# The prior-bias stage and the first query/key/value projection put into one stage, with the low parts of the weights made by GpSimd

## The edit

The two stages become one. Before its loop, the 32 keys of query tile 0 are counted. Then come four turns, one a batch, each of 24 groups of projection matmuls: in groups 0 to 10 three keys each (two in group 10) of query tile 2b+1 are counted ahead of the group, in groups 12 to 22 those of tile 2b+2. The last turn has no second tile to count. VectorE compares keys six ahead of TensorE's count within a half turn. ScalarE makes one dense or sparse part for a batch in each of groups 4 to 11 and 16 to 23. GpSimd makes the low parts of the three weights, which VectorE made before, adds the parts, and issues the stores of the bias, which SyncE issued before; it no longer issues the loads of x, which SyncE does now. The first chunk of the next batch is split into high and low parts in group 18 of the turn before it.
Bias and its parts are double-buffered where they had four buffers, and the mask is loaded a tile at a time. `prior_block` goes; `projection_block` stays for the second attention layer.

```diff
-def prior_block(nc, io, bias_d):
+def prior_projection_block(nc, io, bias_d, q_d, k_d, v_d):
+    NST = 4
+    NBANK = 4
+    LEAD = 6
+    EACH = 3
+    stages = ["q", "k", "v"]
+    groups = [(n, j) for n in stages for j in range(4)]
+    body = [(s, n, j) for s in range(2) for n, j in groups]
+    GT = len(body)
+    with_hi = [g for g, (_, n, _) in enumerate(body) if n != "v"]
+    NHI = len(with_hi)
+    SECOND, SECOND_CHUNK, NEXT = GT // 4, GT // 2, 3 * GT // 4
+    bias_col = {"q": 2, "k": 3}
+    FLOOR, LOGS, LOGGED, PARTS = (1, 13), (2, 14), (3, 15), (4, 16)
+    TP = 2 * B
+    def source(b, s):
+        return io["xT"][:, bass.ds(b * S + s * CH, CH)].rearrange("(k p) n -> p k n", p=P)
+    def counts(g, ahead, last):
+        k = 1 - g // SECOND_CHUNK
+        if last and k == 0:
+            return []
+        n = EACH * (g % SECOND_CHUNK)
+        first, end = (n + ahead if n else 0), n + EACH + ahead
+        return [(k, j) for j in range(min(first, NSPARSE), min(end, NSPARSE))]
...
+            @block.gpsimd
+            def _(pool):
+                for sem in chunk_done + stored + [part_ready]:
+                    pool.sem_inc(sem, ONE)
+                pool.sem_inc(same_used, NSAME)
+                pool.sem_inc(count_used, 2)
+                pool.sem_inc(bias_ready, 2)
+                pool.sem_inc(primed, 1)
+                for n, name in enumerate(stages):
+                    pool.wait_ge(w_hi_done, n + 1)
+                    pool.sem_inc(passed)
+                    pool.tensor_tensor(w_lo[name][:, :, :], w_in[n % 2][:, :, :],
+                                       w_hi[name][:, :, :].bitcast(F32), ALU.subtract).then_inc(w_lo_done, 1)
+                with pool.Fori(0, B) as it:
+                    for n in range(TP):
+                        k, b = n // B, n % B
+                        pool.wait_ge(part_ready, it * (2 * TP) + (2 * (n + 1) + ONE))
+                        pool.sem_inc(passed)
+                        if n >= 2:
+                            pool.wait_ge(bias_stored[n % 2], it * (16 * B) + 16 * (n // 2))
+                            pool.sem_inc(passed)
+                        pool.tensor_tensor(bias[:, n % 2, :], sparse_part[:, n % 2, :], dense_part[:, n % 2, :],
+                                           ALU.add).then_inc(bias_ready, 1)
+                        pool.wait_ge(bias_ready, it * TP + (n + 1 + 2))
+                        pool.sem_inc(passed)
+                        pool.dma_start(bias_d[b, bass.ds(it * (2 * P) + k * P, P), :], bias[:, n % 2, :])\
+                            .then_inc(bias_stored[n % 2], 16)
+                    for i in range(2):
+                        pool.wait_ge(bias_stored[i], it * (16 * B) + 16 * B)
+                        pool.sem_inc(passed)
...
+                for n, name in enumerate(stages):
+                    if n == 2:
+                        sp.wait_ge(w_lo_done, 1)
+                        sp.sem_inc(passed)
+                    sp.dma_start(w_in[n % 2][:, :, :], io["aW" + name].rearrange("(k p) n -> p k n", p=P))\
+                        .then_inc(w_loaded[n % 2], 16)
+                    if n < 2:
+                        sp.dma_start(x_in[n][:, :, :], source(0, n)).then_inc(x_loaded[n], 16)
...
+                def turn(b, last=False):
+                    for k in range(2):
+                        if k == 1:
+                            sp.wait_ge(off_ready, b * 2 + 1)
+                            sp.sem_inc(passed)
+                        sp.dma_start(mask_w[k][:, :], io["prior_mask"][bass.ds(b * (2 * P) + k * P, P), :])\
+                            .then_inc(mask_loaded[k], 16)
...
+                        if g in (2, SECOND + 2) and not last:
+                            half = g // SECOND
+                            sp.wait_ge(x_lo_done[half], b + 1)
+                            sp.sem_inc(passed)
+                            sp.dma_start(x_in[half][:, :, :], source(b + 1, half)).then_inc(x_loaded[half], 16)
+                with sp.Fori(0, B - 1) as b:
+                    turn(b)
+                turn(B - 1, True)
...
+                def split(b, s):
+                    act.wait_ge(x_loaded[s], b * 16 + 16)
+                    act.wait_ge(chunk_done[s], b + ONE)
+                    for k in range(KT):
+                        act.activation(x_hi[s][:, k, :], x_in[s][:, k, :], ACT.Identity,
+                                       bias=cols[:, 0, k:k + 1]).then_inc(x_hi_done, 1)
+                def part(it, k, n):
+                    b, is_sparse = n // 2, n % 2
+                    i = (k * B + b) % 2
+                    if is_sparse:
+                        if b == 0:
+                            act.wait_ge(logs_ready, it * 2 + (k + 1))
+                        act.activation(sparse_part[:, i, :], logs[:, k, :], ACT.Copy, scale=sparse[:, b:b + 1])\
                             .then_inc(part_ready, 1)
-                        if b == 0:
-                            act.wait_ge(sparse_ready, t + 1)
-                        act.activation(sparse_part[:, b, :], lnc[:, t % 2, :], ACT.Copy, scale=sparse[:, b:b + 1])\
-                            .then_inc(part_ready, 1)
+                        return
+                    if b == 0:
+                        act.wait_ge(off_ready, it * 2 + (k + 1))
+                    act.wait_ge(bias_ready, it * TP + (k * B + b + 1))
+                    act.activation(dense_part[:, i, :], off[:, :], ACT.Copy, scale=dense_lam[:, b:b + 1])\
+                        .then_inc(part_ready, 1)
+                def turn(b, last=False):
+                    for g, (s, name, j) in enumerate(body):
+                        if g == SECOND:
+                            split(b, 1)
+                        if g == NEXT and not last:
+                            split(b + 1, 0)
+                        if name != "v":
+                            act.wait_ge(stored[g % NST], b * (32 * GT // NST) + (32 * (g // NST) + ONE))
+                            act.wait_ge(group_done, b * GT + (g + 1))
+                            act.activation(st_hi[g % NST][:, :], bank[g % NBANK][:, :], ACT.Identity,
+                                           bias=cols[:, bias_col[name], j:j + 1]).then_inc(hi_done, 1)
+                        for k in range(2):
+                            if g == LOGS[k]:
+                                act.wait_ge(floor_ready, b * 2 + (k + 1))
+                                act.activation(logs[:, k, :], logs[:, k, :], ACT.Ln).then_inc(ln_ready, 1)
+                            if 0 <= g - PARTS[k] < 2 * B:
+                                part(b, k, g - PARTS[k])
+                split(0, 0)
+                with act.Fori(0, B - 1) as b:
+                    turn(b)
+                turn(B - 1, True)
...
+                def compare(it, k, j):
+                    n = k * NSPARSE + j
+                    dve.wait_ge(same_used, it * (2 * NSPARSE) + (n + 1))
+                    dve.tensor_scalar(same[:, n % NSAME, :], iota16[:, :], key_t[:, k, j:j + 1], None,
+                                      ALU.is_equal).then_inc(same_ready, 1)
...
+                def floor(it, k):
+                    dve.wait_ge(same_used, it * (2 * NSPARSE) + (NSPARSE * (k + 1) + NSAME))
+                    dve.wait_ge(part_ready, it * (2 * TP) + ONE)
+                    dve.tensor_scalar(logs[:, k, :], count[k][:, :], 0.5, None, ALU.max).then_inc(floor_ready, 1)
+                    dve.tensor_scalar(pen[:, :], count[k][:, :], 0.5, MASKED, ALU.is_lt, ALU.mult)\
                         .then_inc(count_used, 1)
-                    if t > 0:
-                        dve.wait_ge(part_ready, 2 * B * t)
-                    dve.tensor_scalar(off[:, :], mask_u[:, t, :], 1.0, 1.0 / SCALE,
+                def dense(it, k):
+                    dve.wait_ge(mask_loaded[k], it * 16 + 16)
+                    dve.wait_ge(part_ready, it * (2 * TP) + (k * TP + ONE))
+                    dve.tensor_scalar(off[:, :], mask_w[k][:, :].bitcast(U8), 1.0, 1.0 / SCALE,
                                       ALU.subtract, ALU.mult).then_inc(off_ready, 1)
-                    dve.wait_ge(ln_ready, t + 1)
-                    dve.wait_ge(count_used, t + 1)
-                    dve.scalar_tensor_tensor(out=lnc[:, w, :], in0=lnc[:, w, :], scalar=1.0 / SCALE,
-                                             in1=pen[:, w, :], op0=ALU.mult, op1=ALU.add)\
-                        .then_inc(sparse_ready, 1)
-
-            @block.gpsimd
-            def _(pool):
-
-                for t in range(NQ):
-                    if t > 0:
-                        pool.wait_ge(stored, 16 * B * t)
-                    for b in range(B):
-                        pool.wait_ge(part_ready, 2 * (t * B + b + 1))
-                        pool.tensor_tensor(bias[:, b, :], sparse_part[:, b, :], dense_part[:, b, :], ALU.add)\
-                            .then_inc(bias_ready, 1)
+                def logged(it, k):
```

(190 more changed lines are left out.)

35 lines of the change are left out of this document (10 added, 25 removed).

## The computation

```python
Q, K, V = (proj(Wq, bq), proj(Wk, bk), proj(Wv, bv))     # x @ W.T + b, 16 heads of 32
lam = LAMBDA_MAX * jnp.exp(-ALPHA * u_prev.reshape(Bb))
use_sparse = lam >= SPARSE_THRESHOLD
prior_bias = jnp.where(prior_mask[:Ss, :Ss], 0.0, -1.0)
bias = lam[:, None, None, None] * prior_bias[None, None]
dense_out = softmax(scores + bias) @ V
...
idx = prior_indices[:Ss]                                  # 32 named keys for each query
sparse_out = softmax over the valid named keys alone, duplicates counted
out = jnp.where(use_sparse[:, None, None, None], sparse_out, dense_out)
```

## Baseline

| what | us |
|---|---|
| median of 3 runs (4332.41 to 4348.3) | 4336.5 |
| the profiled execution | 4337.25 |
| its span | 4335.6 |
| PE busy | 3831.1 (88%) |
| DVE busy | 3024.0 (70%) |
| ACT busy | 2559.3 (59%) |
| POOL busy | 936.6 (22%) |

### One profiled run, no edit

How to read it: one execution, slowest core, us unless ns; L and a number is a source line. 1 busy time by engine, 2 the same in 40 slices (tenths; PEclk the granted TensorE clock), 3 DMA queues, 4 the chain that set the end, 5 groups by cost and what they waited for, 6 DMA issues and landing times. The chain is left out here.

```text
span 4335.6 us, 105204 instructions
## 1 busy us (share of the span) xinstructions
PE 3831.1 (88%) x33858; PEld 2873.9 (66%) x33868; DVE 3024.0 (70%) x5614; ACT 2559.3 (59%) x4629; POOL 936.6 (22%) x1363
## 2 busy tenths in 40 slices
PE   6569989999999996999699989989999997885995
PEld 2257767777777774777466666666666665663784
DVE  8823279899899993222688878878888886676324
ACT  2422168788788882222577777767777775443231
POOL 2400000000000000000444444444445441000245
PEclk9789989999999998999799999999999998997997
DMA  1255465546456433333899999999999996433469
GB/s 71 87 180 181 148 171 148 144 132 162 123 148 158 129 97 132 128 134 113 270 322 322 330 295 327 324 325 295 331 328 326 323 329 210 132 122 124 144 212 334
DMA packets 381725, 900.52 MB, mean 208 GB/s; under 512 B 68738, under 2 KB 138114, under 8 KB 381058
## 3 DMA queue, kind: packets, MB, share of 16 engines
q1 hardware_dynamic: 310242, 601.76, 42.9%
q0 software_dynamic: 69216, 288.93, 21.7%
q10 hardware_dynamic: 1728, 3.15, 0.2%
HBM read 503.99 MB, written 389.60 MB: 206 GB/s over the span
## 5 line engine op out<-in xcount | busy, mean ns | idle before, releaser
L1147 DVE CUSTOM_DVE_ANT_0 ab_scores<-ab_scores,ab_added 128x1024 f32<-128x1024 f32 x512 | 630.0, 1231 | 269.3 <-PE ab_scores L1227 224.4
L617 DVE CUSTOM_DVE_ANT_0 aa_scores<-aa_scores,aa_added 128x1024 f32<-128x1024 f32 x512 | 628.8, 1228 | 104.0 <-PE aa_scores L680 100.3
L584 ACT ACTIVATE aa_prob<-aa_scores,aa_negmax 128x1024 f32<-128x1024 f32 x512 | 570.8, 1115 | 144.4 <-DVE aa_negmax L617 137.3
L1084 ACT ACTIVATE ab_prob<-ab_scores,ab_negmax 128x1024 f32<-128x1024 f32 x512 | 570.8, 1115 | 119.3 <-DVE ab_negmax L1147 110.1
L1207 PE MATMUL ab_bank<-ab_ident,ab_prob 128*128 128x128 f32 x4096 | 624.5, 276 | 11.1 <-DVE ab_u_sb L1134 2.4
L1207 PEld LDWEIGHTS ab_bank<-ab_ident,ab_prob 128*128 128x128 f32 x4096 | 502.6, 141 | 132.5 <-DVE ab_u_sb L1134 33.3
L1215 PE MATMUL ab_bank<-ab_r,ab_q 128*128 128x384 f32 (+2 forms) x1152 | 520.7, 461 | 78.0 <-DVE ab_r L1116 22.5
L691 PE MATMUL aa_bank<-aa_ident,aa_prob 128*128 128x128 f32 x4096 | 535.9, 274 | 0.8 <-DVE aa_probT L634 0.8
L691 PEld LDWEIGHTS aa_bank<-aa_ident,aa_prob 128*128 128x128 f32 x4096 | 482.3, 141 | 72.3 <-issue 2.0
L932 POOL DMA_DIRECT2D ab_added<-position_scores x512 | 274.4, 536 | 719.2 <-DMA position_scores<-ab_u_sb 563.3
L680 PE MATMUL aa_scores<-aa_k,aa_q 128*128 128x512 f32 x1024 | 373.9, 446 | 38.0 <-issue 14.9
(11 more groups left out here) (269 smaller groups left out, 6381.7 us busy)
## 6 DMA issues: line engine op xcount, KB each, us to landing
position_scores<-ab_u_sb SPq DMA_DIRECT2D x512, 132.0 KB, 5.6
aa_added<-prior_bias SPq DMA_DIRECT2D x128, 512.0 KB, 3.8
ab_added<-position_scores POOLq DMA_DIRECT2D x128, 512.0 KB, 7.9
position_scores<-ab_u_sb SPq DMA_DIRECT2D x512, 116.0 KB, 4.7
ab_added<-position_scores POOLq DMA_DIRECT2D x128, 448.0 KB, 5.9
position_scores<-ab_u_sb SPq DMA_DIRECT2D x512, 100.0 KB, 4.2
ab_added<-position_scores POOLq DMA_DIRECT2D x128, 384.0 KB, 5.5
position_scores<-ab_u_sb SPq DMA_DIRECT2D x512, 84.0 KB, 3.7
```

Source lines behind the costliest of these rows:

```text
L584: act.activation(prob[u % NP][:, :], scores[u % 2][:, :], ACT.Exp, bias=negmax[:, u % 4:u % 4 + 1], scale=-1.0, accum_out=den[:, tt % 2, h ...
L617: dve.tensor_tensor_reduce(out=dst[:, :], in0=dst[:, :], in1=added[tt % NADD][:, :], scale=-SCALE, scalar=3e38, op0=ALU.add, op1=ALU.min, ...
L1084: act.activation(prob[u % NP][:, :], scores[u % 2][:, :], ACT.Exp, bias=negmax[:, u % 4:u % 4 + 1], scale=-1.0, accum_out=den[:, tt % 2, h ...
L1147: dve.tensor_tensor_reduce(out=dst[:, :], in0=dst[:, :], in1=added[u % NADD][:, :], scale=-SCALE, scalar=3e38, op0=ALU.add, op1=ALU.min, a ...
```

## Expected

TensorE was taken to bound the merged stage: start at 40 us, 289 projection, 96 counts, 8 back, 17 borders, 3 end, near 437 instead of 540, 103 us saved, perhaps 115; forecast 4,230 us, range 4,205 to 4,262.

## Timing with the edit

The edit saved 2.8% of the run time.

| what | before | after |
|---|---|---|
| median us (4 runs each) | 4340.3 (4332.4 to 4348.3) | 4215.8 (4211.8 to 4219.5) |
| profiled execution | 4337.25 | 4216.03 |
| its span | 4335.6 | 4214.2 |
| first projection matmul at | 250.9 | 39.5 |
| last matmul of the projection at | 537.8 | 414.8 |

The ratio is 0.9719, with a 95% interval of 0.9706 to 0.9733: 124.5 us less by the medians. In the two profiled executions 119.7 us of it are gone when the attention starts; the unchanged rest took 3784.0 and 3782.3 us.

What follows compares the result with a forecast made beforehand.

Steps and rivals of the forecast that it cites:

- That TensorE would set the pace, and VectorE follow: Merged stage, per half turn: TensorE needs 50 us (36 projection, 14 counts), VectorE 38 us, so VectorE keeps up.
- the price of a comparison, 677 ns: Prior stage: 256 comparisons at 677 ns put at 156 us; in the merged stage 32 per half turn put at 22 us.
- the sign and the size of the saving: Whole kernel: faster by over 0.5% with chance 0.96; 103 us saved by the stage's end, perhaps 115 with fewer half-clock restarts.
- That hiding the comparisons behind the projection's matmuls saves the time: Merged stage: VectorE's comparisons are hidden behind the matmuls, and TensorE sets the pace if VectorE can follow.
- the first projection matmul at 40 us: Opening: tile 0 counted near 30 us, then GpSimd's low parts at 5 us for each of three weights, behind the loads.
- The 448 counts at 214 ns, 96 us: Merged loop: TensorE's 448 count matmuls at the warm 214 ns add 96 us.
- 289 us of projection as before: Merged stage: the projection takes the same 289 us as in the kernel before, from 251 us to last store at 540.
- gave back 8 us: Merged stage: 8 us taken off the sum for splits made ahead of a turn.
- Borders between half turns, 2.5 us for each of seven, 17 us: Merged loop: at each border the first comparison waits for the eviction before it, idling TensorE 2.5 us, 17 us over seven.
- The last bias rows, 3 us at the end: End of the merged stage: the last bias rows add about 3 us.
- the sum had 434 without its 3 us for the end: Merged stage's end: the sum put it near 437 us, the last 3 us for bias rows, where it ended at 540.
- The way to slower, TensorE at its half clock all through: Merged stage: engine waits keep matmuls at 430 ns, 1,600 taking 688 us, about 4,530 us; slower by over 0.5%: chance 0.02.

## Looking back

### Why the prediction was right, and where its terms were off

The main cause of the 124.5 us: the counting of the named keys ran in a stage of its own at VectorE's pace, about 26 us a tile, while TensorE needs some 14 us for a tile's counts. In the merged stage it runs beside the projection at TensorE's pace. The runs show two halves of it. With GpSimd's adds cut to 64 columns in the kernel before, the attention started 59.9 us sooner: this much was VectorE held up by GpSimd's adds, and the comparisons' own busy time fell from 156.3 to 105.6 us with it. Of the 119.7 us that the profiled executions differ by at the attention's start, this leaves 60 us. They are TensorE's other idle time, which was not taken apart by a run: in the trace of before, 53.3 us between the last count and the first projection matmul, in which the weights are loaded and the first chunk is split (48.0 us were left of them with the short adds), VectorE's operations on the count, and three pauses of 3.5 us before the turns with restarts after them. In the merged stage's loop TensorE waits for 9.4 us in all. How much of this two stages in the old order could have gained, with the weights loaded and the chunks split ahead, no run shows.

That TensorE would set the pace, and VectorE follow: right. With 210 count matmuls left out the time fell by 36 us, to 4179.8. VectorE was busy for 30 us of a half turn (12 groups of the projection with one tile's counts) of 49, where the prediction had put 38 of 50. Most of the surplus in the forecast came from the price of a comparison, 677 ns, taken from the kernel before. That figure is a mean of durations that overlap: 256 times 677 ns are 173 us and not the 156 that the prediction put beside it, and 156.3 us over 256 are 610 ns. Nor is 610 what a comparison costs by itself, but what it cost beside GpSimd's adds; in the merged loop it was 474 ns, busy time over count. The prediction took the hold-up for VectorE's own work. That left the sign and the size of the saving right, since it priced the merged stage by TensorE, but it did not see why the prior stage was slow.

That hiding the comparisons behind the projection's matmuls saves the time: only partly so. With the 32 keys of a half turn compared and counted in one block ahead of the projection the kernel took 4221.3 us, 5.5 more, and the trace puts the loss down to a GpSimd add that fell on three of the six borders and stretched VectorE's copy of the keys there from 0.2 us to between 1.3 and 1.7 us; the half turns without it took 48.7 us, no longer than with the keys spread. Once nothing holds VectorE up, a comparison starts every 404 ns and its two count matmuls take about 430, so they need no matmuls of the projection to hide behind. What has to lie beside the projection is the rest: adds, operations on the count, splits and evictions.

The opening, "the first projection matmul at 40 us", because GpSimd's three subtractions for the low parts come late: 39.5 measured, with 5.8, 4.7 and 6.0 us for the subtractions, where 5 us had been put. The number was right by luck, as the path was another. The last low part was ready at 32.0 us. TensorE waited for VectorE, whose comparisons of tile 0 lasted until 34.7 us, as the subtractions held them up, and whose split of the first chunk came behind them.

The 448 counts at 214 ns, 96 us: 222 ns in place, 99 us.

The step that failed is the sum's "289 us of projection as before". This term was read from first matmul to last store, and it held pauses and restarts that the merged stage does not have. 96 groups at the warm pace of 2.75 to 2.80 us are 265 us. Of the 287 us from first to last matmul before, 10.5 us were three pauses ahead of turns, and most of the other 11 matmuls at 430 ns after them, at the start and between half turns. The prediction gave back 8 us for it, of 22 that were in it. With the first chunk of each turn split at the start of that turn again, as in the kernel before, the pauses grew from 1.5 to 4.1 us, and the attention started 13.0 us later in the trace, 5 of them from matmuls at the half clock; the medians differ by 10.5 us.

Borders between half turns, 2.5 us for each of seven, 17 us: six cost 1.5 us each, 9 us. TensorE keeps its full clock over such a pause, and the last turn has no second half's tile to wait for, so there are six and not seven.

The last bias rows, 3 us at the end: right, at 4 us. GpSimd issued its last bias store at 416.7 us, when the last store of the values was out too, and the attention's first load followed 7.1 us after that store of the values; in the kernel before it was 2.9 us.

Together: the stage's last store was issued at 417 us, where the sum had 434 without its 3 us for the end. These 17 us are 12 of the projection's term net of what was given back, and 8 of borders, less 3 for the counts. At the attention's start the saving was 119.7 us instead of 103. The forecast of 4,230 us had 4 of these 17 us in it already, and missed the measured 4,215.8 by 14.

That GpSimd makes the low parts of the weights got no price beyond GpSimd's own time. It costs more: with VectorE making them the kernel took 4206.5 us, 9.3 less, 4.7 of them shown in the opening.

The way to slower, TensorE at its half clock all through, did not come about: the granted clock was 1.00 in the loop.

### What to carry to other kernels

Before a duration from a trace is used as a price, see what ran beside it: take the median and the longest, or the pace of a stretch in which the neighbour is idle. A stage's length is no price for its work either; count its matmuls at their warm pace and list the pauses and restarts on their own, since a merge keeps the first and may drop the second. Work of an engine that another holds up belongs beside a stage that is bound by a third engine, and a helper's subtraction that takes 5 us and stalls its neighbour is dearer than 2.3 us on the neighbour itself. A mean duration times a count is not busy time where instructions overlap; divide the busy time by the count instead. And when a kernel with work in blocks comes out slower, compare the stretches one by one before the blocks are blamed: here three of the six half turns behind a border were no slower than with the keys spread.

### What the runs showed of the hardware

VectorE and GpSimd in each other's way. A comparison (f16 to bf16, 1,024 columns) started every 404 ns with GpSimd idle. During GpSimd's adds of two f32 operands, 2.48 us apart, one comparison came through for each add; a copy of 32 keys, 0.17 us by itself, took 1.31 to 1.68 us where it met such an add. TensorE's counts show it, in its timeline of the kernel before:

```profile
76.47 1.00 PE L213 MATMUL pr_count<-pr_same,pr_ident 128*128 128x512 bf16 x2 [1.89 <-DVE pr_same L170]
...
78.95 1.03 PE L213 MATMUL pr_count<-pr_same,pr_ident 128*128 128x512 bf16 x2 [1.49 <-DVE pr_same L170]
...
81.44 13.59 PE L213 MATMUL pr_count<-pr_same,pr_ident 128*128 128x512 bf16 x49 [1.45 <-DVE pr_same L170]
```

The Trainium skill's page "SBUF — State Buffer", section "Who interferes with whom", says that VectorE in its two-port modes and GpSimd take one pair of ports in turn, and that the one that comes second is blocked for the other's whole instruction. If the comparison runs in such a mode, one passes between two adds by that rule, and the trace agrees: one for each 2.48 us.

TensorE's clock. After 1.5 us of idle at a border the granted clock stayed at 1.00, the higher level of 2.4 GHz. After the pauses of 4.1 us (chunk split late) it was 0.72 over a window of 6 us with the pause's end in it, and most matmuls in the first 4 us after the pause started 430 ns apart, which is the lower level of 1.2 GHz. With the keys in one block, over 10 us with the pause's end in them, it was 0.70 after 3.0 us of idle, 0.83 after 2.7, and 1.00 after 2.8, so the length of the pause alone did not decide. The windows of the last two follow (the clock is the third number from the end). At the higher level the count matmuls came every 214 ns and the projection's every 229 to 233.

```profile
189.00:199.00 10.00, 9.35 (x36) 3.94 (x37) 9.89 (x25) 0.00 (x0) 0.56 (x1) 0.83 0.38 137
290.00:300.00 10.00, 9.58 (x45) 4.29 (x46) 10.00 (x26) 0.00 (x0) 0.55 (x1) 1.00 0.35 122
```

The Trainium skill's page "TensorE: Matmul & The Clock Gate", section "Wait — 56ns, not 53.3ns?", gives 426.7 ns from start to start for 512 columns at the lower level and 215.7 at the higher. The traces agree for the counts, at 427 and 214 ns; the projection's 229 to 233 ns is 6 to 8% above it.
